# The second layer's narrow product and gates for eight tiles at once, and the low-rank products cut into two passes

## What was changed

The y2 product, its sum on VectorE and the gates of layer 2 are formed for all eight tiles at once. The y2 banks are three instead of two and take three, three and two tiles. TensorE's order becomes: `out_x` of tiles 0 to 3, y2 of all tiles, `out_x` of 4 to 6, the first half of `out_x` of tile 7, then the low-rank products in two kinds of pass: the three matmuls with G (`lora_g`) of tiles 0 to 3, the three with B2 (`lora_b`) of tiles 0 to 3, `lora_g` of 4 to 6, the second half of `out_x` of 7, `lora_b` of 4 to 6, and last the halves of tile 7. ScalarE moves ten of the sixteen squares of a group instead of twelve, GpSimd six instead of four.

```diff
-        Y2_BANK = [0, 1]
-        OUT_BANK = [4, 5, 6, 7, 2, 3, 0]
+        Y2_BANK = [0, 1, 2]
+        OUT_BANK = [4, 5, 6, 7, 3, 0, 1]
...
-        HALF_BANK = [1, OUT_BANK[0]]
+        HALF_BANK = [2, OUT_BANK[0]]
+        TRIPLES = [(t, min(t + TRIPLE, T)) for t in range(0, T, TRIPLE)]
...
+        SQUARES = [(a, b) for a in range(QUARTERS) for b in range(QUARTERS)]
+        ON_ACT, ON_POOL = SQUARES[:10], SQUARES[10:]
...
-            move_hg(1, ON_ACT[:2 * QUARTERS])
-            exp_shifted(0)
-            move_hg(1, ON_ACT[2 * QUARTERS:])
+            move_hg(1, ON_ACT)
             hgT_high(1)
-            move_hw(0, ON_ACT[:2 * QUARTERS])
-            exp_shifted(1)
-            move_hw(0, ON_ACT[2 * QUARTERS:])
-            hwT_high(0)
-            move_hw(1, ON_ACT)
-            hwT_high(1)
+            exp_shifted()
+            for g in range(2):
+                move_hw(g, ON_ACT)
+                hwT_high(g)
...
-            out_x(0)
-            y2_group(0)
-            out_x(1)
-            out_x(2)
-            out_x(3)
-            y2_group(1)
-            out_x(4)
-            out_x(5)
-            out_x(6)
             for t in range(GROUP):
-                out_lora(t)
+                out_x(t)
+            y2_all()
+            for t in range(GROUP, T - 1):
+                out_x(t)
+            out_x_half(0)
+            for t in range(GROUP):
+                lora_g(*whole(t))
+            for t in range(GROUP):
+                lora_b(*whole(t))
+            for t in range(GROUP, T - 1):
+                lora_g(*whole(t))
+            out_x_half(1)
+            for t in range(GROUP, T - 1):
+                lora_b(*whole(t))
             for h in range(2):
-                out_x_half(h)
-            for t in range(GROUP, T - 1):
-                out_lora(t)
-            for h in range(2):
-                lora(bank[HALF_BANK[h]][:, 0:HALF], T - 1, slice(h * HALF, (h + 1) * HALF))
+                lora_g(*half_of_last(h))
+                lora_b(*half_of_last(h))
...
             layer1_gates(1)
-            y2_sum(0)
-            layer2_shift(0)
             hgT_low(0)
-            layer2_gates(0)
-            y2_sum(1)
-            layer2_shift(1)
+            for n in range(len(TRIPLES)):
+                y2_sum(n)
+            layer2_shift()
             hgT_low(1)
-            layer2_gates(1)
+            layer2_gates()
+            for g in range(2):
+                hw_group(g)
             hwT_low(0)
```

More of the change, by code:

```diff
@@ L55, in adaln_ffn_kernel @@
     GROUP = 4
-    PAIR = 2
+    TRIPLE = 3
     SQ = 32
@@ L178, in by_tile @@
             return v[:, group_tok(g)].rearrange("p (i a n) -> p i a n", i=GROUP, a=QUARTERS)
-        ON_ACT = [(a, b) for a in range(QUARTERS - 1) for b in range(QUARTERS)]
-        ON_POOL = [(QUARTERS - 1, b) for b in range(QUARTERS)]
+        SQUARES = [(a, b) for a in range(QUARTERS) for b in range(QUARTERS)]
+        ON_ACT, ON_POOL = SQUARES[:10], SQUARES[10:]
         def square(v, g, a, b):
@@ L338, in exp_gap, with exp_shifted @@
                                      ACT.Exp).then_inc(exp1, 1)
[L340 to L344, removed]
+            def exp_shifted():
+                act.wait_ge(shift_set, 2)
+                nc.scalar.activation(ex[:, :, :], shifted[:, :, :], ACT.Exp).then_inc(exp2, 1)
             def hwT_high(g):
@@ L473, in x_narrow @@
                 last.then_inc(xn_mm, 1)
-            def y2_group(g):
+            def y2_all():
                 pe.wait_ge(gn_sc, 1)
[L478 to L483, removed]
-                    else:
[L485 to L488, removed]
+                pe.wait_ge(hg_on_act, len(ON_ACT) * T // GROUP)
+                pe.wait_ge(hg_on_pool, len(ON_POOL) * T // GROUP)
+                for n, (a, b) in zip(Y2_BANK, TRIPLES):
+                    if n < 2:
+                        pe.wait_ge(xn_sc, T - 1 + n)
+                    else:
+                        pe.wait_ge(g_lo, 1)
+                    for t in range(a, b):
+                        last = nc.tensor.matmul(bank[n][:, (t - a) * N2:(t - a + 1) * N2], hgT[:, tok(t)],
+                                                G_narrow[:, :], start=True, stop=True)
                     last.then_inc(y2_mm, 1)
@@ L501, in out_x @@
                 elif OUT_BANK[t] in Y2_BANK:
-                    pe.wait_ge(y2_set, T // PAIR - 1 + Y2_BANK.index(OUT_BANK[t]))
+                    pe.wait_ge(y2_set, Y2_BANK.index(OUT_BANK[t]) + 1)
                 else:
@@ L509, in out_x_half @@
                 if h == 0:
-                    pe.wait_ge(y2_set, T // PAIR)
+                    pe.wait_ge(y2_set, len(TRIPLES))
                 else:
@@ L513, in out_x_half, with whole, half_of_last @@
                 x_part(bank[HALF_BANK[h]][:, 0:HALF], T - 1, slice(NX + h * HALF, NX + (h + 1) * HALF))
-            def lora(dst, t, cols):
+            def lora_g(dst, t, cols):
                 pe.wait_ge(g_lo, 2)
+                pe.wait_ge(hg_lo, t // GROUP + 1)
+                product(dst, three(hgT_hi[:, tok(t)], hgT_lo[:, tok(t)], G_hi[:, cols], G_lo[:, cols]),
+                        first=False, last=False)
+            def lora_b(dst, t, cols):
                 pe.wait_ge(b2_lo, 1)
-                pe.wait_ge(hg_lo, t // GROUP + 1)
                 pe.wait_ge(hw_lo, t // GROUP + 1)
-                product(dst,
-                        three(hgT_hi[:, tok(t)], hgT_lo[:, tok(t)], G_hi[:, cols], G_lo[:, cols])
-                        + three(hwT_hi[:, tok(t)], hwT_lo[:, tok(t)], B2T_hi[:, cols], B2T_lo[:, cols]),
+                product(dst, three(hwT_hi[:, tok(t)], hwT_lo[:, tok(t)], B2T_hi[:, cols], B2T_lo[:, cols]),
                         first=False).then_inc(out_mm, 1)
-            def out_lora(t):
-                lora(bank[OUT_BANK[t]][:, :], t, slice(0, O))
+            def whole(t):
+                return bank[OUT_BANK[t]][:, :], t, slice(0, O)
+            def half_of_last(h):
+                return bank[HALF_BANK[h]][:, 0:HALF], T - 1, slice(h * HALF, (h + 1) * HALF)
             for t in range(GROUP):
@@ L673, in hwT_low, with y2_sum, layer2_shift @@
                 minus(hwT_lo[:, group_tok(g)], hwT[:, group_tok(g)], hwT_hi[:, group_tok(g)]).then_inc(hw_lo, 1)
[L675 to L689, removed]
+            def y2_sum(n):
+                a, b = TRIPLES[n]
+                dve.wait_ge(y2_mm, n + 1)
+                nc.vector.tensor_tensor(y2[:, a:b, :],
+                                        bank[Y2_BANK[n]][:, 0:(b - a) * N2].rearrange("p (i c) -> p i c", i=b - a),
+                                        xn[:, a:b, N1:NX], ALU.add).then_inc(y2_set, 1)
+            def layer2_shift():
+                s = slice(0, T)
+                dve.wait_ge(ld_bthr, 16)
+                dve.wait_ge(y2_set, len(TRIPLES))
                 link(nc.vector.tensor_reduce(top[:, s], y2[:, s, ER:ER + E], AX.X, ALU.max))
@@ L696, in layer2_shift, with layer2_gates @@
                                         ALU.subtract).then_inc(shift_set, 1)
-            def layer2_gates(g):
-                s = slice(g * GROUP, (g + 1) * GROUP)
-                dve.wait_ge(exp2, g + 1)
+            def layer2_gates():
+                s = slice(0, T)
+                dve.wait_ge(exp2, 1)
                 nc.vector.tensor_scalar(den[:, s, 1], ex[:, s, E], 1.0, None, ALU.add).then_inc(step_done, 1)
@@ L715, in layer2_gates, with hw_group @@
                                                     ALU.mult, ALU.mult))
+            def hw_group(g):
+                s = slice(g * GROUP, (g + 1) * GROUP)
                 link(nc.vector.tensor_tensor(hw[:, s, :].rearrange("p t (e r) -> p t e r", e=E),
```

## The computation

```python
def cond(x, language_ids, W, Wr, A, B):              # layer 1
    base = einsum('btd,od->bto', x, W)
    logits = einsum('btd,ed->bte', x, Wr) + 5.0 * one_hot(language_ids)
    topw, topi = top_k(logits, 2)
    gates = sum(one_hot(topi) * softmax(topw))
    h = einsum('btd,erd->bter', x, A)
    return base + 2.0 * einsum('bter,bte,eor->bto', h, gates, B)

def ffn(x, W_base, b_base, W_gate, W_thr, b_thr, A, B):   # layer 2
    base = einsum('bsd,od->bso', x, W_base) + b_base
    adapted = softmax(x @ W_gate.T) - sigmoid(x @ W_thr.T + b_thr) / 8
    weights = maximum(adapted, 0); weights = weights / sum(weights)
    h = einsum('nd,erd->ner', x, A)
    return base + 2.0 * einsum('ner,ne,eor->no', h, weights, B)

out = x + ffn(cond(x, ...), ...)
```

## Baseline

| What | Before |
|---|---|
| median of three runs | 75.25 us (74.64 to 75.47) |
| profiled execution: its own time / its span | 75.31 / 73.5 us |
| TensorE matmuls busy | 70.1 us (95%), 412 instructions |
| VectorE, ScalarE, GpSimd busy | 45.4 (62%), 33.3 (45%), 10.6 (14%) us |
| chain that ended last | TensorE 95%, VectorE 1% |
| bias added to one 128x512 output, VectorE | 690 ns |
| widening one group of hwT (ScalarE) / its low part (VectorE) | 620 / 670 ns |
| store of one 256 KB tile, issue to landing | 2.0 us |

### One profiled run, no edit

The page is one execution under the profiler, slowest core; times in us unless marked ns, Lnnn a source line. Parts: engine busy times, 40 slices in busy tenths (PEclk is TensorE's granted clock), DMA queues, the critical chain, the costliest instruction groups (busy, mean ns, idle before and its releaser), DMA issues.

```text
span 73.5 us, 1207 instructions
## 1 busy us (share of the span) xinstructions
PE 70.1 (95%) x412; PEld 63.2 (86%) x412; DVE 45.4 (62%) x126; ACT 33.3 (45%) x89; POOL 10.6 (14%) x27
## 2 busy tenths in 40 slices
PE   5999999999999999999999999999999999999950
PEld 5599899999999999999888887888888888998840
DVE  2174299985790898893188995896891193303560
ACT  5320445754935720539980199469819920000000
POOL 2200000000798000006000050041016000000000
PEclk9999999999999999999999999999999999999999
DMA  0799999999200000000000000000000025430374
GB/s 7 222 291 271 359 363 393 354 343 319 104 1 0 0 0 0 0 13 0 0 4 0 0 0 0 0 0 0 0 0 0 9 81 204 166 119 0 144 272 155
DMA packets 6101, 7.71 MB, mean 105 GB/s; under 512 B 720, under 2 KB 4048, under 8 KB 6096
## 3 DMA queue, kind: packets, MB, share of 16 engines
q1 hardware_dynamic: 6096, 7.65, 31.5%
HBM read 5.55 MB, written 2.10 MB: 104 GB/s over the span
## 4 chain that ended last, share of the span: by engine, by line
PE 95%; DVE 1%; issue 0%
PE bank L390 67%; PE bank L405 21%; PE bank L412 3%; PE bank L487 3%; PE bank L400 2%; DVE xT_sb L750 1%
## 5 line engine op out<-in xcount | busy, mean ns | idle before, releaser
L390 PE MATMUL bank<-F_hi,xT_hi 128*128 128x274 f32 (+2 forms) x68 | 22.7, 334 | 0.0
L390 PE MATMUL bank<-F_hi,xT_lo 128*128 128x274 f32 (+2 forms) x68 | 22.6, 332 | 0.0
L390 PE MATMUL bank<-F_lo,xT_hi 128*128 128x274 f32 (+2 forms) x68 | 22.5, 331 | 0.0
L390 PEld LDWEIGHTS bank<-F_hi,xT_lo 128*128 128x128 f32 x68 | 12.8, 189 | 1.3
L390 PEld LDWEIGHTS bank<-F_lo,xT_hi 128*128 128x128 f32 x68 | 12.8, 189 | 1.1
L390 PEld LDWEIGHTS bank<-F_hi,xT_hi 128*128 128x128 f32 x68 | 12.8, 188 | 1.1
L724 DVE TENSOR_TENSOR xT_sb<-bank,b_sb 128x512 f32<-128x512 f32 x7 | 4.8, 690 | 9.2 <-PE bank L390 9.2
L405 PE MATMUL bank<-M2T_hi,W_lo 128*128 128x240 f32 (+1 forms) x32 | 9.4, 320 | 0.0
L405 PE MATMUL bank<-M2T_lo,W_hi 128*128 128x240 f32 (+1 forms) x32 | 9.0, 328 | 0.0
L283 ACT COPY hgT<-W_sb 32x128 f32<-32x128 f32 x24 | 7.1, 297 | 4.0 <-DVE W_sb L663 3.5
L283 ACT COPY M2T_sb<-W_sb 32x128 f32<-32x128 f32 x24 | 7.1, 297 | 3.8 <-DVE W_sb L663 3.3
(11 more groups left out here) (93 smaller groups left out, 100.6 us busy)
## 6 DMA issues: line engine op xcount, KB each, us to landing
xT_sb<-in_xT_dram SPq DMA_DIRECT2D x4, 512.0 KB, 8.0
out_dram<-xT_sb SPq DMA_DIRECT2D x7, 256.0 KB, 2.0
M2T_sb<-in_M2T_dram SPq DMA_DIRECT2D x3, 325.0 KB, 5.7
W_sb<-in_W_dram SPq DMA_DIRECT2D x3, 256.0 KB, 5.3
M1T_sb<-in_M1T_dram SPq DMA_DIRECT2D x1, 272.0 KB, 7.0
W_sb<-in_W_dram SPq DMA_DIRECT2D x2, 128.0 KB, 2.2
B_sb<-in_B_dram SPq DMA_DIRECT2D x1, 256.0 KB, 8.9
B2T_sb<-in_B2T_dram SPq DMA_DIRECT2D x1, 256.0 KB, 5.3
```

The costliest lines, as they stand in the source:

```text
L390: mm = nc.tensor.matmul(dst, lhsT, rhs, start=first and n == 0, stop=last and n == len(terms) - 1)
```

## Timing with the edit

The kernel now needs 0.87% more time.

| | Before | After |
|---|---|---|
| median of 22 runs each | 75.17 us (74.64 to 75.90) | 75.61 us (75.02 to 76.15) |
| ratio to before, 95% interval | | 1.0087 (1.0064 to 1.0111) |
| profiled execution: its own time / its span | 75.31 / 73.5 us | 75.46 / 73.7 us |

The account below looks back on a forecast made before the run. TensorE was taken to bound the kernel where the change acts. From 75.25 us, less 0.1 for one turn fewer and plus 0.1 for crowded stores, the forecast was 75.25 us, no change, range 74.7 to 75.8 us.

Parts of the forecast that it names:

- TensorE bounds the kernel, and lighter helpers are worth nothing: From the second y2 group to the last bias sum TensorE runs without a gap; VectorE, ScalarE and GpSimd have slack.
- No new wait for the layer-2 gates: Gates start after y2 of all tiles; hwT ready at 59.5 us, TensorE asks at 61.0, so 1.5 us of slack.
- One turn from y2 to the wide product fewer, worth 0.1 us: First wide matmul after y2 takes 0.32 us to the next start, neighbours about 0.23; one turn fewer saves 0.1 us.
- The crowded stores at the end, allowed 0.1 us: Tiles 4 to 6 come out 0.7 us apart instead of 1.4, crowding stores before the last halves; cost 0.1 us.
- the way to the slower side: Crowded stores of tiles 4 to 6 delay the last half's landing, plus a short hwT wait before B2: 76.1 us.
- Two terms of 0.1 us that cancelled each other: 0.1 us saved by one turn fewer from y2 to the wide product, and 0.1 us allowed for the crowded stores.

## Looking back

### Why the prediction was wrong

The main cause that the traces show is the crowd of stores at the end. Tiles 4, 5 and 6 used to leave VectorE 1.4 us apart and now leave it 0.7 us apart, just ahead of the two halves of the last tile. The transfers are then full (381, 375 and 332 GB/s in the half-microseconds from 71.0 to 72.5 us, where before they had 324, 356 and 279), and the last half lands later. From the start of the last bias sum to the end of the span it is 2.85 and 2.86 us in two profiles of the kernel after and 2.61 us in the kernel before: 0.24 us more, of the 0.44 us between the medians.

Changes to this part alone move that stretch. Putting tiles 4 to 6 alone back to one product per tile gave 2.60 us and a time of 1.0016 of the kernel before. Letting tile 4 out earlier, with the passes still split, gave 2.68 us and 1.0015. Leaving out tile 4's store gave 2.59 us and 1.0006. Splitting these three tiles alone on the kernel before gave 2.90 us and 1.0022. Holding one more store back into the crowd gave 3.20 us and 1.0095.

Point by point:

- **TensorE bounds the kernel, and lighter helpers are worth nothing: right.** TensorE's stream from the first product of x to the last bias sum is 51.14 us before and 51.17 us after, and 51.1 to 51.2 us in every kernel that was run. VectorE became 3.3 us lighter and ScalarE 2.6 us, and neither moved the end.
- **No new wait for the layer-2 gates: right.** The low-rank input of the B2 pass was put at 59.5 us against a need at 61.0 us. It was ready at 58.8 us and asked for at 60.9 us. The estimate was on the careful side because the exponential began at 49.96 us, where before it began at 51.02 us behind squares that ScalarE had to move; so the gates started at 50.45 us and not at 51.3 us.
- **One turn from y2 to the wide product fewer, worth 0.1 us: wrong, a small term.** The first wide matmul after y2 does take 0.32 us to the next start instead of 0.23 us. But its own start is early by as much: from the first of eight y2 matmuls to the second wide one it is 1.17 us, which is 0.94 us of y2 and one usual 0.23 us. With sixteen in one block it is 2.11 us, or 1.88 + 0.23. A turn costs nothing, so there was nothing to save.
- **The crowded stores at the end, allowed 0.1 us: the step that failed.** The mechanism was named, both as a term of the sum and as the way to the slower side, but it was sized at less than half of what it is: the stretch grew by 0.24 us. The prediction asked whether VectorE keeps up with outputs 0.7 us apart, and did not lay the bytes out in the same way. In the kernel after, tile 5's data begin at about 70.6 us. From there 0.79 MB (two tiles and two halves) at 363 GB/s, the mean of the three full half-microseconds, end at 72.8 us (an estimate), as they do. Undisturbed, the last data would have been through 1.8 us behind the start of the last bias sum, as in the kernel before, at 72.6 us.

With these two terms as measured the sum is 75.17 + 0.03 + 0.24 = 75.44 us, where 75.61 us was measured. The time lay inside the stated range of 74.7 to 75.8 us, but a change beyond the noise was there where none was forecast. Two terms of 0.1 us that cancelled each other made the forecast of no change, and neither had the right size.

The Trainium skill, "DMA: Bandwidth & Descriptors", Specifications, gives about 358 GB/s as the HBM limit per core. The trace is near it but not bound by it: 332 to 381 GB/s by half-microsecond once the transfers are full. By the page's figure 0.26 MB cost 0.73 us where nothing absorbs them (an estimate from that page). Here the same bytes added to the crowd cost 0.35 us.

What stays open is the size of the rest. The stretch explains 0.24 us of the 0.44 us between the medians, or of the 0.65 us by the ratio. When the kernel after was run again beside other runs of before, the medians were 0.27 us apart, which the traces explain in full, and the ratio was 1.0061 (1.0023 to 1.0099). The reordering of the three tiles alone gave medians 0.36 us apart and a ratio of 1.0022 (0.9988 to 1.0057), so its time by itself shows no loss beyond the noise.

The part ahead of TensorE's stream scatters by more than any of this: the stream began between 18.97 and 19.99 us in the eight profiled executions. In six of them a wait for a piece of M2T stands in the chain ahead of it. Where that wait begins at 2.1 us, it took 2.9 us in the second profile of the kernel after and 3.9 us where the three tiles alone were split on the kernel before, and the stream began at 18.97 and 19.91 us, later by the same 1.0 us or nearly so. Whether that scatter also has a systematic part in the kernel after wasn't settled, since there is one trace per run.

### What to carry to other kernels

Where one engine is saturated to the end, what comes last is its last output and the stores behind it, so a reordering that leaves its sum of work alone can still lose by making the outputs bunch up. Lay out the bytes of the last outputs by their release times and the measured rate before splitting a pass, pauses included. Here a form that finishes output by output spread the stores over the compute. Passes over several outputs were harmless early: tiles 0 to 3 stayed split in the kernel with tiles 4 to 6 put back, and its stretch was 2.60 us. At the tail they cost 0.24 to 0.29 us.

### What the runs showed of the hardware that was not expected

The time from issue to landing of a store depends on what is ahead of it. The 128 KB stores had a median of 1.9 us in the kernel before, and 2.1 us with three tiles just ahead of them. With a fourth tile ahead it was 2.5 us. Issuing took longer too; why was not tested. The issues of the last two stores, before, after, and with tile 3's store held back (duration min/median/max in ns, first and last start in us):

```profile
L232 SPq DMA_DIRECT2D out_dram<-xT_sb x2: 341/362/384, 70.7 to 71.4; - x2
```

```profile
L233 SPq DMA_DIRECT2D out_dram<-xT_sb x2: 400/424/447, 70.7 to 71.3; - x2
```

```profile
L236 SPq DMA_DIRECT2D out_dram<-xT_sb x2: 567/568/569, 70.9 to 71.6; - x2
```
